# Cross-attention and mixture of experts: scatters split around POOL's roots, query low halves and query products moved forward

### Which function is being tuned?

```python
# per batch of 8, 256 tokens x 256; context 77 x 256
Qn, Kn, Vn = ln(Q), ln(ctx), ln(ctx)
q, k, v = heads(Qn @ wq), heads(Kn @ wk), heads(Vn @ wv)   # 16 heads of 64
attn = einsum('bhqd,bhkd->bhqk', l2norm(q), l2norm(k))      # no softmax
x1 = Q + (attn @ v) @ wo + bo
x3 = x + x1 + gelu(ln(x1) @ w1 + b1) @ w2 + b2
z = ln(x3)
scores = sigmoid(z @ router.T)      # 16 experts, 2 of 4 groups, then top 4
out = x3 + sum_over_chosen(weight * expert(z)) + shared(z)
```

### What was edited?

TensorE: `queries(b + 1, 1)` comes ahead of `middle_transposes(b)`. ScalarE: its squares follow in that order. VectorE: the low half of the first query tile of the next batch is made at the end of a step, ahead of the combine weights; in a step, the second low half and `z_norm` come ahead of the block and hidden low halves and the x statistics, and `queries_sums(b + 1, 1)` ahead of `mlp_in_low(b)`. POOL: the four scatters of a batch's first token tile come ahead of the roots of x, the other four behind them.

```diff
@@ TensorE, step(b)
                 queries(b + 1, 0)
+                queries(b + 1, 1)
                 middle_transposes(b)
-                queries(b + 1, 1)
@@ ScalarE, step(b)
                 squares(b + 1, 0)
+                squares(b + 1, 1)
                 mlp_in(b)
-                squares(b + 1, 1)
@@ VectorE, step(b)
-                queries_lo(b, 0)
+                if b == 0:
+                    queries_lo(0, 0)
                 if live(b - 3):
                     slot_rows(b - 3)
+                queries_lo(b, 1)
+                if live(b - 2):
+                    z_norm(b - 2)
                 if b > 1:
                     blocks_low(b + 1)
                 if live(b - 1):
                     h_low(b - 1, 0)
-                if live(b - 2):
-                    z_norm(b - 2)
                 if live(b + 2):
                     x_statistics(b + 2)
-                queries_lo(b, 1)
@@
+                queries_sums(b + 1, 1)
                 mlp_in_low(b)
-                queries_sums(b + 1, 1)
                 queries_norm(b + 1, 0)
@@
                 queries_norm(b + 1, 1)
+                queries_lo(b + 1, 0)
                 if live(b - 2):
                     combine_weights(b - 2)
@@ VectorE, behind the steps
-            queries_lo(7, 0)
             slot_rows(4)
@@ POOL, step(b)
+                if live(b - 3):
+                    scatter(b - 3, (0,))
                 if live(b + 2):
                     x_scales(b + 2)
                 if live(b - 3):
-                    scatter(b - 3)
+                    scatter(b - 3, (1,))
                 attended_scales(b)
```

### What did one profiled run look like?

How to read it: one execution, slowest core, us unless ns; L and a number is a source line. 1 busy time by engine, 2 the same in 40 slices (tenths; PEclk the granted TensorE clock), 3 DMA queues, 4 the chain that set the end, 5 groups by cost and what they waited for, 6 DMA issues and landing times.

```text
span 565.5 us, 10456 instructions
## 1 busy us (share of the span) xinstructions
PE 484.1 (86%) x3400; PEld 440.5 (78%) x3400; DVE 390.9 (69%) x893; ACT 309.1 (55%) x561; POOL 318.9 (56%) x317
## 2 busy tenths in 40 slices
PE   6899988999998798799789888698882999999942
PEld 5477777789997698689689887687872999997832
DVE  4754656777699477786686988677771576753786
ACT  4467455764748337356275557457441687875310
POOL 5487866537354764656665567512777666674000
PEclk9999999999999989899899998879787899999986
DMA  6246059999999800101001543355544666643952
GB/s 214 75 144 228 3 188 306 307 335 335 321 331 339 308 15 21 64 1 54 32 30 56 178 172 107 134 168 172 186 150 148 190 202 201 204 145 123 403 215 79
DMA packets 33913, 97.32 MB, mean 172 GB/s; under 512 B 5213, under 2 KB 22469, under 8 KB 33093
## 3 DMA queue, kind: packets, MB, share of 16 engines
q1 hardware_dynamic: 26389, 76.43, 42.0%
q0 software_dynamic: 6912, 19.93, 9.5%
q10 hardware_dynamic: 560, 0.30, 0.3%
HBM read 74.33 MB, written 60.06 MB: 238 GB/s over the span
## 4 chain that ended last, share of the span: by engine, by line
PE 52%; DVE 20%; POOL 12%; issue 8%; DMA 3%; ACT 2%; SPq 1%; DVEq 0%; POOLq 0%; ACTq 0%
PE bank L499 33%; POOL slots L1914 7%; PE bank L713 7%; PE bank L536 3%; DVE acc L1682 3%; PE bank L556 3%; PE bank L763 2%; DVE qnT_lo L374 2%; POOL choices L1931 2%; DMA slots<-zrow,slot_row 2%; DVE qn L1315 1%; POOL rs_n L1820 1%; DMA kv_z<-in_ctx 1%; PE bank L799 1%; DVE kv_z L1228 1%
## 5 line engine op out<-in xcount | busy, mean ns | idle before, releaser
L1931 POOL DMA_INDIRECT choices<-ybuf,dest_tile x80 | 77.3, 967 | 43.0 <-ACT ybuf L1150 26.8
L1914 POOL DMA_INDIRECT slots<-zrow,slot_row x64 | 73.2, 1144 | 32.9 <-issue 17.6
L1820 POOL TENSOR_TENSOR rs_n<-rs_n,half 128x16 f32<-128x16 f32 (+1 forms) x24 | 71.5, 2981 | 2.0
L499 PE MATMUL bank<-ew,zTr_hi 128*128 x320 | 63.2, 295 | 0.4 <-DVE hp L1658 0.4
L499 PEld LDWEIGHTS bank<-ew,zTr_hi 128*128 128x128 f32 x320 | 52.6, 202 | 0.9 <-issue 0.7
L499 PE MATMUL bank<-ew,zTr_lo 128*128 x160 | 46.8, 292 | 0.0
L713 PE MATMUL bank<-w_hi,h_hi 128*128 128x256 f32 x128 | 38.1, 297 | 2.9 <-DVE h_lo L374 1.6
L763 PE MATMUL bank<-ident,zg 128*128 128x128 f32 x160 | 26.9, 295 | 14.1 <-DMA zg<-slots 14.1
L499 PE MATMUL bank<-W_hi,qnT_hi 128*128 128x256 f32 x128 | 37.3, 292 | 1.5 <-DVE qnT_lo L374 1.5
L499 PE MATMUL bank<-xnT_hi,w_hi 128*128 128x256 f32 x128 | 37.5, 293 | 0.5 <-DVE xnT_lo L374 0.5
L374 DVE TENSOR_TENSOR zTr_lo<-bank,zTr_hi 128x512 fp32r<-128x512 f32 x40 | 27.5, 688 | 15.0 <-ACT zTr_hi L1130 12.9
(11 more groups left out here) (241 smaller groups left out, 1630.8 us busy)
## 6 DMA issues: line engine op xcount, KB each, us to landing
slots<-pad_block SPq DMA_DIRECT2D x16, 2304.0 KB, 23.5
zg<-slots SPq DMA_DIRECT2D x80, 144.0 KB
fin<-choices SPq DMA_DIRECT2D x16, 512.0 KB, 11.1
ew_raw<-in_experts SPq DMA_DIRECT2D x16, 384.0 KB, 4.4
qn<-in_L_xattn_w SPq DMA_DIRECT2D x4, 512.0 KB, 4.7
acc<-in_x SPq DMA_DIRECT2D x4, 512.0 KB, 5.6
out<-acc SPq DMA_DIRECT2D x4, 512.0 KB, 3.3
choices<-ybuf,dest_tile POOLq DMA_INDIRECT x80, 2.6
```

The source lines that it names most:

```text
L499: last = pe.matmul(out_, a, b, start=(n == 0 and m == 0), stop=(n == len(chunks) - 1 and m == 2))
L1820: return pool.tensor_tensor(dst, dst, half[0:dst.shape[0], 0:n], ALU.pow)
L1914: pool.indirect_dma_start(slots, bass.IndirectOffsetOnAxis(slot_row[:, a % 2, TOPK * t + j:TOPK * t + j + 1], 0), zrow[:, a % 2, t, :], No ...
L1931: pool.indirect_dma_start(choices, bass.IndirectOffsetOnAxis(dest_tile[:, k % 8, t:t + 1], 0), ybuf[k % 8][:, t, :], None).then_inc(y_out[ ...
```

### How fast was the old version?

| | before |
|---|---|
| median of 3 | 566.09 us (563.96 to 566.51) |
| profiled execution | 567.24 us, span 565.5 us |
| PE busy | 484.1 us (86%) |
| DVE busy | 390.9 us (69%) |
| POOL busy | 318.9 us (56%) |
| ACT busy | 309.1 us (55%) |
| chain that ended last, by engine | PE 52%, DVE 20%, POOL 12%, issue 8% |
| POOL slots L1914 on that chain | 7% |
| mean granted TensorE clock | 0.942 |

### What was expected?

The prediction took a chain over POOL to bound the steps of batches 3 to 5: 5 us less for each of three steps and 1.5 us for step 6, 16.5 us, less 1.5 us for moved waits; 551 us, range 545 to 559.

### What happened to the run time?

Run time went down by 3.5%.

The changed kernel takes 545.75 us (median of 4, 544.61 to 549.6) against 566.3 us for the kernel before (median of 4 too, 563.96 to 566.65): a ratio of 0.965, 95% interval 0.9599 to 0.97. It is about 20 us faster. The profiled execution of the changed kernel was the slowest of its four, 549.6 us with a span of 547.9 us, so the two traces differ by 17.6 us and not by 20.

A forecast was written before the change was run, and what follows sets the result against it.

The forecast's parts named there:

- The limit before: Steps of batches 3, 4 and 5: bound by a chain over POOL, not by TensorE; step 5 takes 37.65 us.
- What an issue costs: POOL in step 5: eight scatters take 10.4 us of its time, ahead of the root for the middle transposes.
- The split: POOL: four scatters, about 5.2 us, run while x statistics are made; the middle transposes may start 4.4 us earlier.
- Low halves forward: VectorE: making the low halves earlier gives 1 to 2 us ahead of attention, in step 6 too.
- The query product in the stand: TensorE: query product 1 fills the wait ahead of the middle transposes, so PE should hardly stand there.
- VectorE as the next limit: Steps after the change: VectorE, 27.57 us busy in 37.65, becomes the next limit; a period of 32.5 us.
- the 1.5 us it took off: Deduction from the 16.5 us gain for waits moved elsewhere: later transposes delay the MLP input, and TensorE's clock may fall.
- The clock: TensorE, when busier, may get a lower granted clock; one reason for the 1.5 us taken off the gain.
- The term of 5 us a step less: Steps of batches 3, 4 and 5: each 5 us shorter, at a period of 32.5 us.

### Why was the prediction right in direction and range, and its centre 5 us too high?

The main cause of the gain is that POOL no longer waits for the x statistics (5.55 us in step 5) with the row list of the scatters already at hand. The root that attention's norm needs used to stand behind that wait, the roots of x and eight scatters; TensorE stood for it 3.3 us a step ahead of the middle transposes, and its granted clock was lower behind the stand. With only the order of the scatters changed (four of the eight ahead of the roots of x), the kernel takes 554.42 us (0.978 of before). With that order and VectorE's low halves and z_norm forward it takes 546.83 us (0.965), which is the whole gain; which of the two VectorE moves counts was not taken apart, and neither was timed without any other part. Without the scatter order, both other parts together give 560.63 us (0.989).

- **The limit before.** The prediction said that the steps of batches 3 to 5 are bound by a chain over POOL: statistics of x, their roots, eight scatters, the root of attention, the middle transposes. Shown: with the scatter order alone the step fell from 37.7 to 33.0 us, and with everything but the scatter order steps 4 and 5 stayed at 34.9 and 35.7 us. POOL was 22.4 us busy in a step of 37.76 us, less than PE or VectorE, and still set it. The Trainium skill, in Perfetto Trace Analysis under Optimization Strategy, says to find the gaps of the engine that should be saturated and to follow the semaphore behind each; the trace agrees, as the gap of 3.27 us ahead of the middle transposes led over VectorE's norm to POOL, to which the busy shares did not point:

```profile
273.45 0.66 PE L700 MATMUL bank<-ident,arena 128*128 128x128 f32 x4 [3.27 <-DVE arena L1304]
```

- **What an issue costs.** The prediction counted eight scatters as 10.4 us of POOL's time, and that is right. In the kernel before most scatters take 0.96 us, one begins every 1.27 us, and the data lands at a median of 2.4 us, which the root behind the last of them does not wait for. The Trainium skill, in Perfetto Trace Analysis under DMA Instruction — SWDGE (GPSIMD), says that such an instruction's interval ends when its descriptors are written and not when the data is there; the trace agrees, with 0.96 against 2.4 us.
- **The split.** Root of attention 4.4 us earlier: measured 13.5 us behind the row list in place of 17.9 us. The size was right. The cut in halves has no part in it: with all eight scatters ahead of the roots of x the kernel took 546.77 us, the same within the noise, with the root 13.5 us behind the row list there too.
- **Low halves forward, 1 to 2 us a step.** Right where the scatter order is changed and the query products stay: steps of 31.6 us in place of 33.0, and 30.9 in place of 32.4 in step 6. What they are worth depends on the other parts: without the scatter order the medians show nothing (560.63 us with them, 561.36 us without), and with the scatter order and the query products forward they are worth 3.1 us a step (30.8 in place of 33.9).
- **The query product in the stand.** It was to keep TensorE from standing ahead of the middle transposes, and there is no such wait left. But the other two parts leave only 0.8 us a step for it in three steps, and it costs 2.0 us in step 0. The kernel without it takes 546.83 us, the same as with it. Alone it gives 561.36 us. Put on top of the scatter order with the low halves late, it makes the kernel slower, 558.66 us in place of 554.42 us, which the prediction did not have.
- **The step that failed: VectorE as the next limit, a period of 32.5 us.** The prediction's own times gave TensorE free at 271; with 0.4 us of transposes and 5.8 us of down product that is 277.2, a period of 30.7 us behind the last down product's end at 246.46. It then put 32.5 us, for VectorE, which is busy 27.6 us. Measured: 30.79 us with VectorE 27.2 us busy, and PE waiting for VectorE only 0.9 us in three steps. That is 1.7 us a step for three steps. Beside it, the prediction took step 5's 37.65 us for all three, while step 3 took 39.15 us before: the three steps gained 8.4, 6.9 and 6.9 us, 22.1 us with the fractions kept, where the prediction had 15, and step 6 gained 1.2 us for 1.5. That the median is only 5 us off is in part luck: the losses outside these steps were larger than the 1.5 us it took off, 5.7 us in the profiled execution (below). A busy share below that of TensorE is not a limit by itself; it is one only if a chain through it says so.
- **The clock.** The prediction took something off because a busier TensorE might get a lower clock. Inside the steps the opposite is shown: with hardly a stand left they run at 1.00, the full 2.4 GHz level, where those with a stand of 3.3 us had a mean of 0.95. The term of 5 us a step less should have been near 7: 5.05 us of standing and 1.92 us of PE busy time. In the stretch right behind the stand the granted clock is 0.67, a mean over time at the 1.2 and at the 2.4 GHz level. Over the whole execution the clock is no higher (0.939 against 0.942), and the 6.4 us of PE busy time that left steps 3 to 6 came back outside them, all but 0.9 us: 4.2 us ahead of step 2's down product, where the clock was 0.96 against 0.99, and the rest behind step 6's.

The stretch behind the stand in step 5 of the kernel before, and a later one (columns: stretch, length, PE, PEld, DVE, ACT, POOL, clock, DMA):

```profile
273.40:278.50 5.10, 5.05 (x18) 4.11 (x19) 4.71 (x15) 1.67 (x4) 2.27 (x2) 0.67 0.00 0
278.50:284.20 5.70, 5.70 (x50) 5.70 (x49) 3.83 (x11) 1.01 (x1) 4.20 (x4) 1.00 0.00 0
```

Not all of the gain within the steps reached the end of the profiled execution. From the down product of step 2 to that of step 6 the kernel before takes 146.5 us and the changed one 123.1 us, 23.3 us less. Against that stand 3.6 us before step 2's down product and 2.1 us behind step 6's; the sum is the 17.6 us between the spans. Of the 3.6 us, 2.0 us are the cost of the forward query product in step 0. The rest belongs to this execution more than to the change: it had a granted clock of 0.81 from 10 to 28 us, and the kernel with all eight scatters ahead, whose lists are the same up to there and which had 1.00, came to step 2's down product 2.2 us earlier (165.41 against 167.59).

Of the 2.1 us, 1.3 us lie behind a stand of 2.5 us ahead of the last transposes, between step 6's down product and the next: the transposes and 12 products took 1.11 + 2.29 us, against 0.66 + 1.44 us before, where the stand is 1.3 us. In the kernel without the forward query products the same stand of 2.5 us is followed by the full clock (first the changed kernel, then that one):

```profile
303.80:307.30 3.50, 3.47 (x19) 3.48 (x20) 3.50 (x5) 1.62 (x4) 2.86 (x3) 0.57 0.25 89
302.50:305.50 3.00, 2.96 (x26) 2.97 (x27) 3.00 (x5) 2.43 (x5) 2.39 (x3) 1.00 0.28 101
```

Both kernels with steps of 30.79 us had the low clock there (0.57 and 0.56), and the one without the scatter order, with the same stand, had 1.00. So the lower clock that the prediction feared did come, in one place; that a busier TensorE is its reason is not shown.

### What carries over to other kernels?

In a list that an engine runs in order, look for an instruction whose input comes late and that stands ahead of work already ready; the work behind it pays both for the wait and for its own length, whatever the busy share of that engine. The gains of parts do not add up: the scatter order alone gave 0.978 and the query products alone 0.990, and the two together 0.987. So time the largest part alone and the change without it, and time each of the others with it in place; one of them may be worth nothing, as the query products here. When a stand of TensorE goes, look at the granted clock behind it too: here 1.9 us of a step's 7.0 us were busy time at the lower clock.

### What did the runs show of the hardware?

A stand of TensorE can cost more than its length, and the price depends on more than the stand. Behind a stand of 3.27 us the next query product took 4.34 us in place of 2.77 us, and the mean clock of the step was 0.95. With a stand of 1.8 us ahead of the query transposes, one kernel ran its steps at 0.95 (query products forward, low halves late) and another at 1.00 (only the scatter order changed, low halves late). In the first, the 24 products behind the stand took 4.3 us in place of 2.87 us, and its step is 33.9 us against 33.0 us, although its TensorE has the same work. Even within one execution the price differs: in the kernel with everything but the scatter order, the stretch behind a stand of 2.86 us ran at 1.00, and that behind a stand of 3.04 us at the same place one step later at 0.77, with the same 48 down products in it (5.8 and 7.2 us):

```profile
199.90:205.70 5.80, 5.80 (x51) 5.79 (x49) 5.49 (x17) 2.57 (x4) 3.43 (x3) 1.00 0.04 13
235.18:242.50 7.32, 7.32 (x51) 7.32 (x50) 6.97 (x23) 2.57 (x4) 4.87 (x4) 0.77 0.00 0
```

What makes the clock fall in the one case and not in the other was not tried and stays open.
